# The first gate/up product beside the rounding of the up and down weights, with buffers of its own and the first norm ahead of the weights

**Trace summary.** How to read it: one execution, slowest core, us unless ns; L and a number is a source line. 1 busy time by engine, 2 the same in 40 slices (tenths; PEclk the granted TensorE clock), 3 DMA queues, 4 the chain that set the end, 5 groups by cost and what they waited for, 6 DMA issues and landing times.

```text
span 3650.4 us, 41863 instructions; the slowest of 8 cores (3640.3 to 3650.4 us)
## 1 busy us (share of the span) xinstructions
PE 3139.6 (86%) x14294; PEld 1410.0 (39%) x14342; DVE 2443.6 (67%) x3719; ACT 927.7 (25%) x1048; POOL 101.6 (3%) x165
## 2 busy tenths in 40 slices
PE   0007868699999999999999999999999999999198
PEld 0003333244444444444444444444444444444043
DVE  3774348856795678747885679567884788565733
ACT  3551014302240233112330224013321223022120
POOL 0002100000000000000000000000000000000000
PEclk9999989899999999999999999999999999999599
DMA  8858953364537473556446453746355644645123
GB/s 256 277 180 252 260 137 94 78 190 123 174 121 187 128 195 120 139 161 181 131 120 191 130 172 121 185 124 195 126 136 164 179 133 120 189 103 174 56 84 78
DMA packets 479152, 562.71 MB, mean 154 GB/s; under 512 B 376032, under 2 KB 376032, under 8 KB 473824
## 3 DMA queue, kind: packets, MB, share of 16 engines
q1 hardware_dynamic: 478944, 560.02, 54.0%
HBM read 398.48 MB, written 69.21 MB: 128 GB/s over the span
## 4 chain that ended last, share of the span: by engine, by line
PE 74%; DVE 14%; DMA 4%; issue 4%; ACT 1%; SPq 1%; DVEq 0%; another core or an unknown queue 0%; POOL 0%; ACTq 0%; POOLq 0%
PE psA L858 39%; PE psA L874 24%; PE psA L907 8%; DMA wch<-Wffn 3%; PE psA L924 3%; DVE hbuf L745 2%; ACT wch L415 1%; DVE qf L519 1%; DVE hbuf L732 1%; DVE hm L751 1%; DVE red L493 1%; DVE qb L656 1%; DVE pb L660 1%; DVE hm L757 1%; DVE nm L680 1%
## 5 line engine op out<-in xcount | busy, mean ns | idle before, releaser
L858 PE MATMUL psA<-ring,xqT 128*128 128x512 fp8e4 x8192 | 1783.8, 380 | 127.5 <-DMA ring<-scr_f 71.9
L858 PEld LDWEIGHTS psA<-ring,xqT 128*128 128x128 f16 x8192 | 802.2, 98 | 1107.1 <-issue 153.4
L874 PE MATMUL psA<-ring,hqT 128*128 128x512 fp8e4 x4096 | 890.5, 380 | 13.7 <-DMA hqT<-hbuf 11.5
L445 ACT ACTIVATE gate<-psA,gsc 128x512 f32<-128x512 f32 x512 | 347.2, 687 | 1679.8 <-PE psA L858 1546.8
L745 DVE SCALAR_TENSOR_TENSOR hbuf<-psA,usc,gate 128x512 f16<-128x512 f32 x512 | 380.6, 746 | 386.2 <-PE psA L858 350.6
L874 PEld LDWEIGHTS psA<-ring,hqT 128*128 128x128 f16 x4096 | 401.3, 98 | 500.6 <-issue 20.4
L907 PE MATMUL psA<-lrp,ring 128*128 128x512 bf16 x1504 | 332.0, 381 | 29.2 <-DVE lrp L593 27.6
L772 DVE SCALAR_TENSOR_TENSOR xs<-psA,dsc,xs 128x1024 f32<-128x1024 f32 x64 | 80.2, 1281 | 349.7 <-DMA xs<-x 191.1
L751 DVE TENSOR_REDUCE hm<-hbuf 128x1 f32<-128x1024 f16 x192 | 234.2, 1220 | 21.2 <-DVE hbuf L745 1.8
L907 PEld LDWEIGHTS psA<-lrp,ring 128*128 128x128 bf16 x1536 | 150.7, 98 | 210.6 <-issue 30.8
L924 PE MATMUL psA<-ring,lrp 128*128 128x512 bf16 x496 | 135.5, 435 | 107.5 <-DVE lrp L682 63.9
(11 more groups left out here) (82 smaller groups left out, 1927.2 us busy)
## 6 DMA issues: line engine op xcount, KB each, us to landing
ring<-scr_f SPq DMA_DIRECT2D x384, 512.0 KB, 5.7
ring<-scr_a SPq DMA_DIRECT2D x128, 512.0 KB, 4.6
wch<-Wffn SPq DMA_DIRECT2D x24, 2048.0 KB, 14.9
xs<-x SPq DMA_DIRECT2D x15, 2048.0 KB, 11.2
scr_x<-xs SPq DMA_DIRECT2D x15, 2048.0 KB, 10.1
xs<-scr_x SPq DMA_DIRECT2D x15, 2048.0 KB, 11.2
atf<-Watt SPq DMA_DIRECT2D x16, 1024.0 KB, 10.2
out<-xs SPq DMA_DIRECT2D x8, 2048.0 KB, 9.1
```

Source lines behind the costliest of these rows:

```text
L445: e.activation(gate[n % 4][:], psum(2 * (n % 4), IW), ACT.Silu, scale=gsc[f][:, sub:sub + 1]).then_inc(ac.tick(("gate", f, t, n)), 1)
L858: mm = e.matmul(psum(b + j, IW), ap2(xqT, ct * TT + sub * P, P), bass.AP(ring8[s], ct * IW, [[UB, P], [1, IW]]), start=(ct == 0), stop=(ct ...
L874: mm = e.matmul(psum(2 * sub + cw, 512), ap2(hqT, (k * NJ + j) * TT + sub * P, P), bass.AP(ring8[s], j * C + cw * 512, [[UB, P], [1, 512]] ...
```

**Starting point.**

| | us |
|---|---|
| device time, median of 3 runs (lowest to highest) | 3653.46 (3652.61 to 3655.09) |
| the profiled execution, its own time | 3652.02 |
| its span on the slowest core (the eight: 3640.3 to 3650.4) | 3650.4 |
| PE busy (share of the span) | 3139.6 (86%) |
| DVE busy | 2443.6 (67%) |
| ACT busy | 927.7 (25%) |

**Reference program.**

```python
def _weight_quant(w):                       # to -1, 0, 1 times the mean magnitude
    scale = 1.0 / jnp.clip(jnp.mean(jnp.abs(w)), 1e-05)
    return jnp.clip(jnp.round(w * scale), -1.0, 1.0) / scale
def _act_quant(x):                          # to 8 bits by the row's largest magnitude
    scale = 127.0 / jnp.clip(jnp.max(jnp.abs(x), axis=-1, keepdims=True), 1e-05)
    return jnp.clip(jnp.round(x * scale), -128.0, 127.0) / scale
def _bitlinear(x, w):
    return jnp.einsum('bsi,oi->bso', _act_quant(x), _weight_quant(w))
def ffn(x):                                 # 1024 -> 4096 -> 1024
    return _bitlinear(jax.nn.silu(_bitlinear(x, w_gate)) * _bitlinear(x, w_up), w_down)
def attn(x):                                # mixes each token with the one before
    k, v, sr = xk @ Wk.T, xv @ Wv.T, jax.nn.sigmoid(xr @ Wr.T)
    return (sr * wkv(w, u, k, v)) @ Wo.T    # a recurrence over the tokens
x = x + 0.5 * ffn(_layernorm(x))
x = x + attn(_layernorm(x))
x = x + 0.5 * ffn(_layernorm(x))
```

**Patch.** The gate/up product of the first tile no longer waits for all weights. The norm of the first tile and the rounding of its rows move ahead of the weights (with `cen0`, `xq0` of their own; the scales of gate and up follow once the means are there). The ring's first five buffers, the gates and `hbuf` get memory that the preparation does not use; in return the preparation has six buffers for chunks instead of eight, borrows `atw` and `xs` for the other two, and has one `qf` instead of two. Up chunks from 10 on and all down chunks are scaled, summed and rounded in steps between the pieces of the product; the sums over the down chunks are all on ScalarE. While this product runs the ring has five buffers, behind it eleven again. The conversion of the attention weights begins after "prep", behind the product, and its stores are spread over the first down product. The first tile of `x` is loaded a second time, for the sum behind the down product.

```diff
+    NW0 = 5
...
+        atw = sb0("atw", [P, UB])
...
+        ring = [sb0(f"ring{i}", [P, UB // 2], BF16) for i in range(NW0)]
+        gate = [sb0(f"gate{i}", [P, IW]) for i in range(4)]
...
+        hbuf = sb0("hbuf", [P, NSUB, II], F16)
...
+        wch = [ap2(sb1(f"wch{i}", [P, UB]), 0, UB) for i in range(6)] + [ap2(atw, 0, UB), ap2(xs, 0, UB)]
+        qf = sb1("qf", [P, UB], F16)
+        q8 = [sb1(f"q8{i}", [P, UB], F8) for i in range(2)]
...
+        N0 = 2 * NIW
+        def slot(n):
+            return n % NW0 if n < N0 else (5, 6, 7, 8, 9, 10, 1, 2, 3, 4, 0)[(n - N0) % NW]
+        def before(n):
+            if n < N0:
+                return n - NW0
+            return N0 - NW0 + n - N0 - (NW - NW0) if n < N0 + NW else n - NW
...
         # SyncE
+            CAST_AT = ([("gu0", k) for k in range(11, 16)] + [("dn0", k) for k in range(5)]
+                       + [("dn0", k // 2) for k in range(10, 16)])
             def after(ph, t, k):
+                for a in range(16) if t == 0 else ():
+                    if CAST_AT[a] == (ph, k):
+                        cast_store(a)
+                        if a + 2 < 16:
+                            cast_load(a + 2)
...
+            for m in range(7):
+                chunk(m)
+            e.wait_ge(dv.sem, dv.val(("xread", 0, 0)))
+            chunk(7)
+            for m in range(16):
+                e.wait_ge(dv.sem, dv.val(("t1", m)))
+                chunk(m + 8)
+                ternary_store(m)
+                if m == 0:
+                    turn_xq(0, 0, xq0)
+                if 9 <= m <= 11:
+                    unit_load(2 * (m - 9))
+                    if m < 11:
+                        unit_load(2 * (m - 9) + 1)
+            for n in range(NW0, N0):
+                unit_load(n)
+                if n >= 11:
+                    ternary_store(n + 5)
+            for m in range(21, 24):
+                ternary_store(m)
+            e.wait_ge(dv.sem, dv.val("prep"))
+            cast_load(0)
+            cast_load(1)
+            for n in range(N0, len(units)):
+                unit_load(n)
...
         # ScalarE, one call behind each piece n of the first gu(0, 0)
+            def prep_side(n):
+                if n < 5:
+                    scaled(11 + n)
+                elif n < 19 and (n - 5) % 2 == 0:
+                    abs_sum(16 + (n - 5) // 2)
+                elif n == 18:
+                    abs_sum(23)
+                elif 20 <= n < 28:
+                    scaled(16 + n - 20)
...
         # VectorE, one step behind each piece of the first gu(0, 0)
+            def prep_rest():
+                for m in range(10, 16):
+                    ternary(m)
+                    yield
+                for _ in range(12):
+                    yield
+                weight_mean(2)
+                yield
+                for m in range(16, 24):
+                    ternary(m)
+                    yield
+                for i in range(2):
+                    e.wait_ge(q8_st[i].sem, q8_st[i].val(22 + i))
+                e.memset(prepd[:], 0.0).then_inc(dv.tick("prep"), 1)
```

More of the change, by code:

```diff
@@ L67, in build_pass @@
     NSLOT = NCT + 2
+    SUM_BANK = (0, 1, 6)
     SLOT_FIRST = {0: 0, 1: 2, 2: 5, 3: 8, 4: 11, 5: 14, 6: 17, 7: 20, 8: 23, 9: 26}
@@ L143, in build_pass @@
         wkd = sbt("wkd", [P, 1])
+        prepd = sbt("prepd", [P, 1])
         hs = sbt("hs", [P, NSUB])
@@ L156, in build_pass @@
         sctx.close()
+        sctx = contextlib.ExitStack()
+        atw = sb0("atw", [P, UB])
+        junk = sb0("junk", [P, UB], F16)
+        sctx.close()
         kvr_sb = [sbt(nm, [P, NCT, TT], F16) for nm in ("k_sb", "v_sb", "sr_sb")]
@@ L161, in build_pass, with sb1 @@
         sctx = contextlib.ExitStack()
[L162 to L170, removed]
+        ring = [sb0(f"ring{i}", [P, UB // 2], BF16) for i in range(NW0)]
+        gate = [sb0(f"gate{i}", [P, IW]) for i in range(4)]
+        lctx = contextlib.ExitStack()
+        cen0 = [lctx.enter_context(nc.sbuf_tensor(f"cen0{i}", [P, C], F32)) for i in range(NSUB)]
+        xq0 = [lctx.enter_context(nc.sbuf_tensor(f"xq0{i}", [P, C], F16)) for i in range(NSUB)]
+        lctx.close()
+        hbuf = sb0("hbuf", [P, NSUB, II], F16)
+        wctx = contextlib.ExitStack()
+        def sb1(name, shape, dt=F32):
+            return wctx.enter_context(nc.sbuf_tensor(name, shape, dt))
+        wch = [ap2(sb1(f"wch{i}", [P, UB]), 0, UB) for i in range(6)] + [ap2(atw, 0, UB), ap2(xs, 0, UB)]
+        qf = sb1("qf", [P, UB], F16)
+        q8 = [sb1(f"q8{i}", [P, UB], F8) for i in range(2)]
+        wctx.close()
+        ring += [sb0(f"ring{i}", [P, UB // 2], BF16) for i in range(NW0, NW)]
         ring8 = [r.bitcast(F8) for r in ring]
-        hbuf = sb0("hbuf", [P, NSUB, II], F16)
         hqT = sb0("hqT", [P, NIC, TT], F16)
-        gate = [sb0(f"gate{i}", [P, IW]) for i in range(4)]
         xnT = sb0("xnT", [P, NCT, XW], BF16)
@@ L178, in build_pass @@
         wctx = contextlib.ExitStack()
-        def sb1(name, shape, dt=F32):
-            return wctx.enter_context(nc.sbuf_tensor(name, shape, dt))
         ob = sb1("ob", [P, TT + 1])
@@ L232, in chunk, with ternary_store @@
             def chunk(m):
[L233 to L240, removed]
+                e.dma_start(wch[m % 8], wf_in[m, :, :]).then_inc(ch_in[m % 8].tick(m, 16), 16)
+            def ternary_store(m):
                 e.wait_ge(dv.sem, dv.val(("tern", m)))
                 e.dma_start(scr_f[m, :, :], q8[m % 2][:]).then_inc(q8_st[m % 2].tick(m, 16), 16)
-            for i in range(2):
-                e.wait_ge(q8_st[i].sem, q8_st[i].n)
             def cast_load(a):
@@ L253, in cast_store, with turn_xq @@
                 e.dma_start(scr_a[a, :, :], atb[a % 2][:]).then_inc(at_st[a % 2].tick(a, 16), 16)
-            def turn_xq(f, t):
+            def turn_xq(f, t, src=xq):
                 for sub in range(NSUB):
                     e.wait_ge(dv.sem, dv.val(("xq", f, t, sub)))
-                    e.dma_start_transpose(ap3(xqT, sub * P, NCT, TT, P), xq[sub][:]
+                    e.dma_start_transpose(ap3(xqT, sub * P, NCT, TT, P), src[sub][:]
                                           ).then_inc(xqT_in[sub].tick((f, t), 16), 16)
@@ L286, in after @@
                     turn_xq(1, t)
+                if ph == "gu0" and t == 0 and k == 15:
+                    e.dma_start(xs[:], x_rows(x_in, 0)).then_inc(x_ld.tick(("d1", 0), 16), 16)
                 if ph == "dn0" and t == 0 and k == ND - 1:
@@ L292, in after @@
                     turn_xq(0, t + 1)
[L293 to L299, removed]
                 if ph == "gu0" and k == 1 and t >= 2:
@@ L336, in after, with unit_load @@
                     e.dma_start(xs[:], x_rows(scr_x1, t + 1)).then_inc(x_ld.tick(("wo", t + 1), 16), 16)
[L339 to L344, removed]
+            used_up = [0]
+            def unit_load(n):
+                ph, t, k = units[n]
+                if before(n) >= 0:
+                    e.wait_ge(pe.sem, pe.val(("unit", before(n))))
+                    while used_up[0] <= before(n):
+                        used_up[0] += 1
+                        after(*units[used_up[0] - 1])
+                if t == 0 and ph in ("gu0", "dn0"):
+                    m = (k % 2) * 8 + k // 2 if ph == "gu0" else 16 + k
+                    e.wait_ge(q8_st[m % 2].sem, q8_st[m % 2].val(m))
                 if ph in ("kvr", "wo") and t == 0:
@@ L347, in sync_prog @@
                     e.wait_ge(at_st[a % 2].sem, at_st[a % 2].val(a))
-                dst = ring[n % NW] if ph in ("kvr", "wo") else ring8[n % NW]
-                e.dma_start(dst[:], unit_src(ph, k)).then_inc(w_in[n % NW].tick(n, 16), 16)
+                dst = ring[slot(n)] if ph in ("kvr", "wo") else ring8[slot(n)]
+                e.dma_start(dst[:], unit_src(ph, k)).then_inc(w_in[slot(n)].tick(n, 16), 16)
+            for m in range(7):
[23 more added lines that the diff above has]
+                unit_load(n)
             for n in range(len(units) - NW, len(units)):
@@ L378, in root, with cast @@
                 e.tensor_tensor(rstd[:], ry[:], rt[:], ALU.mult).then_inc(po.tick(("rstd", key)), 1)
-            root(("q", 0, 0))
-            for a in range(16):
+            def cast(a):
                 e.wait_ge(at_in[a % 2].sem, at_in[a % 2].val(a))
@@ L385, in gpsimd_prog @@
                 e.tensor_copy(atb[a % 2][:], atf[a % 2][:]).then_inc(po.tick(("cast", a)), 1)
+            root(("q", 0, 0))
+            for a in range(16):
+                cast(a)
             for r in range(NT + 1):
@@ L404, in abs_sum, with scaled @@
                 own()
-                e.activation(junk[:], wch[m % 8][:], ACT.Abs, accum_out=red[:, m:m + 1]
+                e.activation(junk[:], wch[m % 8], ACT.Abs, accum_out=red[:, m:m + 1]
                              ).then_inc(ac.tick(("abs", m)), 1)
+            def scaled(m):
+                if m % 8 == 0:
+                    e.wait_ge(dv.sem, dv.val(("winv", m // 8)))
```

(99 more changed lines are left out.)

**After the run.** New time over old: 1.0043, so close to no change.

| | before | after |
|---|---|---|
| device time, median of 4 runs each, us | 3653.03 (3652.31 to 3655.09) | 3668.38 (3667.68 to 3670.07) |
| span of the profiled execution, us | 3650.4 | 3666.1 |
| PE, DVE, ACT busy, us | 3139.6, 2443.6, 927.7 | 3156.8, 2425.5, 942.5 |

The kernel became slower: ratio 1.0043, 95% interval 1.0028 to 1.0058, or 15.4 us. The first gate/up product did end earlier, and all but 2 us of it was gone 43 us later, when the down product began.

The account below looks back on a forecast made before the run. The prediction saw the first gate/up product held by the whole weight preparation. Ending it near 310 us instead of 400 gives 90 us, less 10 for the conversion, about 80: 3573 us, range 3550 to 3602.

Parts of the forecast that it names:

- the charge for the conversion: Attention weights' conversion, now behind the preparation and sharing the DMA: 10 us charged for a later down or key product.
- the end of the product: First gate/up product: forecast to end near 310 us instead of 400, the 90 us gain in the sum.
- 10 us for the later start of the down product or of the key product.: Behind the first product: conversion's 16 MB loaded and 8 MB stored share DMA with hbuf turns and down product; 10 us.
- The prediction's own way to slower: First product starves on five buffers, ends near 380 us; conversion stands bare before key product, 51 us: 3684 us; chance 0.03.
- The product's end near 310 us instead of 400.: First gate/up product, run during the preparation, ends near 310 us instead of 400, stall included.
- The start: First gate/up product: expected to start near 175 us, with units 0 and 1 storable from about 162 us.
- The old length: First gate/up product: its length in the kernel before, taken as 102 us, which it was not expected to keep.
- The stall: First gate/up product: 25 to 30 us charged for units waiting behind down chunks and stores, with five buffers.
- Everything behind is unchanged.: Rest of the kernel, behind the down product's or key product's later start: no change in time claimed.
- The down weights ready at about the same time: Preparation: down weights ready at about the time the first gate/up product ends, near 310 us.

**Why the prediction was wrong.**

The main cause, outright: the conversion of the attention weights had been hidden beside the first gate/up product and now stands behind it, in front of the key product. With fourteen of its sixteen chunks left out the changed kernel took 3622.1 us instead of 3659.8, both with plain DMAs in place of transposing ones: 38 us less, and 24 us less than the kernel before with plain DMAs (3646 us). In its old place it held the product up nowhere: TensorE made its 512 matmuls without a wait, and the waits from there to the end of the down product were 11.5 us in all. In the kernels as measured the chain of waits gained 33 us at the product and lost 49 between it and the key product.

Of the 95 us between the forecast and the result about 39 lie in the charge for the conversion (10 us forecast, 49 lost) and 57 in the end of the product (90 us forecast, 33 gained). Either step alone puts the time above the range (3612 and 3630 us, with the other as forecast), and with the product as it came it is the conversion that turns the gain into a loss.

**"10 us for the later start of the down product or of the key product."** This step failed, and it set the sign of the result. The prediction saw that the conversion came behind the preparation and that its traffic would share the DMA, but priced it as a small delay beside the down product. The whole of it costs more: from 365 to 505 us the DMA engines were 96.5% busy at 293 GB/s, and the last cast ended at 504.8. Two orders show in the changed kernel. SyncE had the first stores of the conversion ahead of the turns: the rows of the first turn were rounded at 372.7 us, the turn went out at 397.0, and the 33 us were gone by the end of the down product (last matmul at 480.1 us, 480.4 before). GpSimd had the norm's root behind the sixteenth cast: VectorE waited 20.0 us for it instead of 3.1, and the key product started at 524.2 us instead of 508.4. A third stands behind these: ScalarE may write the key product's output only when the last store has left. In the changed kernel with plain DMAs (3659.8 us), putting the turns ahead brought the down product's last matmul to 435.1 us instead of 473.6 and the time did not fall (3662.0 us); with the root ahead of the last eight casts and the turn of the normed rows ahead of the last eight stores as well it fell to 3647.2, and the key product then stopped 22.4 us for the last store.

The prediction's own way to slower had the mechanism, a conversion that stands bare before the key product, at 3 chances in 100. Its 51 us (16 loads of 1 MB at the full rate) lie close to the 49, but that is luck: the sixteen conversions took 137 us, from 367.6 to 504.8, most of it beside the down product, and the loss came by the two orders.

The trace agrees with a rule of the Trainium skill, "DMA: Bandwidth & Descriptors", section "Rules for kernel authors", which says to overlap DMA with computing by issuing early and waiting late: before, the DMA was 97.4% busy from 310 to 420 us with TensorE at work; after, 13% busy from 255 to 308 us while TensorE worked. The page's reason is the fixed setup cost; what lost its cover here were the transfers themselves, 16 MB loaded and 8 MB stored.

**"The product's end near 310 us instead of 400."** The 400, and the 102 us for the old product, were misread: the chain holds 464 of its 512 matmuls, and the whole took 112.2 us, its last matmul starting at 409.8. After, the last matmul started at 366.9, and the rows that the next step needs came 33 us earlier. Four terms were mis-sized or missing.

- The start: 186 us, not 175. The mean over the up weights came at 156 us, 8 us later than before.
- The old length: 112 us, not 102.
- The stall: 25 to 30 us were charged, and TensorE waited 43 us for units after its first piece, 36 of them up to 255 us. The rounding of chunk 10 stood on VectorE behind the first piece of the product, so the next down chunk was requested only at 194.9 us, 18 us after SyncE was done with the request ahead of it. And the stores of rounded chunks took 14.0 us to land (median) behind 2 MB loads, so that VectorE's second passes waited 12.1 us for them. That a late small transfer waits for large ones ahead of it fits the Trainium skill, "DMA: Bandwidth & Descriptors", section "Two DMAs through the same engine are not ordered", by which descriptors within one queue of one DMA engine start in order.
- VectorE's step had no term. Besides its two passes of 2.29 us it holds a piece of the product and a maximum on the same engine, 6.4 to 7.3 us in all. Eight steps took 53 us, where the matmuls of eight pieces would take 28 us at the old product's rate (112 us for 32). With the passes over the down chunks left out the product ended 17 us earlier and the time fell by 20 us; ScalarE's step of 4.5 us then set the pace.

**"Everything behind is unchanged."** This held. From the start of the key product to the end of the span it was 3141.9 us, 3142.0 before. Of the 17 us more of busy TensorE 15 lie in the first product and 3 in the down product: from 308 to 367 us a matmul took 418 ns on average, 383 in the old product, at a mean granted clock of 0.86. About 5 us of this were on the chain: 168 matmuls in 42.0 us, where the old product's rate gives 36.8.

**"The down weights ready at about the same time"** as the product's end held too, at 367 us, which is why the conversion, told to wait for them, began so late.

**What to carry to other kernels.**

When a stage is moved earlier, look at what used to run in its shadow: that work now needs another shadow, and if the next stage is short and its own transfers are on the path, the work comes out in full. Price it by the bytes that the DMA must move there, then read each engine's program for what stands behind it. Here putting the turns ahead on SyncE alone only moved the wait to the norm's root on GpSimd (3662.0 us against 3659.8). And where work is put in steps between pieces of a product, sum for each engine all that a step holds, the piece's own work too. And a piece of a chain is not the whole of a stage: read a stage's length from its own instructions.

**What the runs showed of the hardware.**

The 160 transposing DMAs cost the kernel before about as much as plain DMAs of the same blocks in 256 B pieces: 3648.6 against 3646 us. What differs is how long SyncE is held: the first two plain copies of `hbuf` held it for 0.6 to 1.2 us each in the kernel after with plain DMAs (later ones for up to 7.8 us), the transposing ones for 4.9 to 10.9 us in the kernel after.

TensorE's granted clock in the kernel after was 1.00, the upper of its two levels, from 175 to 205 us; 0.68 from 205 to 255 us, where it was busy for 18 of 50 us (so part of the stretch at 1.2 and part at 2.4 GHz); and 0.54, nearly all at the lower level, from 367 to 410 us, where it was idle but for two matmuls. In the kernel before it showed 1.00 from 160 to 200 us too, where no matmul ran, so waiting alone does not account for the fall.
